# Signs of a sort's merges over partitions: from VectorE to ScalarE, with a stage's last exchange in two halves

## What was changed

The multiplication by the signs leaves VectorE. ScalarE does it in place, bank by bank, as an activation `Copy` with a scale per partition, and counts `before_turn` up. Its upper copy of bank b - 2 stands behind the signs of bank b in its program. The last exchange of the stage before (distance 1, stages 0 to 6) is made over two halves of 1024 columns each, and each half counts `half_ready`. For n = 1 the keys lie in `key_b`, so TensorE turns from `key_b` there.

```diff
             for n in range(1, PART_BITS + 1):
                 turned_before = 2 * (n - 1) * banks
-                for b in range(banks):
-                    dist = 1 << (n - 1)
-                    act.wait_ge(after_turn, turned_before + b + 1)
-                    nc.scalar.copy(upper[:, bank(b, BANK // 2)].rearrange("p (m d) -> p m d", d=dist),
-                                   turned[:, bank(b)].rearrange("p (m t d) -> p m t d", t=2, d=dist)[:, :, 1, :]
-                                   ).then_inc(upper_ready, 1)
+                dist = 1 << (n - 1)
+                of = key_a if n > 1 else key_b
+                for b in range(banks + 2):
+                    if b < banks:
+                        act.wait_ge(half_ready, 2 * (n - 1) + b // 2 + 1)
+                        nc.scalar.activation(of[:, bank(b)], of[:, bank(b)], ACT.Copy, scale=turn[:, n:n + 1]
+                                             ).then_inc(before_turn, 1)
+                    if b >= 2:
+                        act.wait_ge(after_turn, turned_before + b - 2 + 1)
+                        nc.scalar.copy(upper[:, bank(b - 2, BANK // 2)].rearrange("p (m d) -> p m d", d=dist),
+                                       turned[:, bank(b - 2)].rearrange("p (m t d) -> p m t d", t=2, d=dist)[:, :, 1, :]
+                                       ).then_inc(upper_ready, 1)
...
                             if way == 0:
-                                out, inp = turned[:, c * P:(c + 1) * P], key_a[:, c * P:(c + 1) * P]
+                                of = key_a if n else key_b
+                                out, inp = turned[:, c * P:(c + 1) * P], of[:, c * P:(c + 1) * P]
...
+            def exchange_halves(to, of, dist):
+
+                for h in range(2):
+                    cols = bank(h, COLS // 2)
+                    a = pairs(of[:, cols], dist)
+                    compare(pairs(to[:, cols], dist), a[LOW], a[HIGH], LOW, HIGH).then_inc(half_ready, 1)
...
-                    for b in range(banks):
-                        v.tensor_scalar(key_a[:, bank(b)], at[:, bank(b)], turn[:, n:n + 1], None, ALU.mult
-                                        ).then_inc(before_turn, 1)
+                    assert at is (key_a if n > 1 else key_b)
...
                     if at is turned:
                         exchange_turned_back(to, n)
+                    elif j or n == PART_BITS:
+                        exchange(to, at, 1 << j)
                     else:
-                        exchange(to, at, 1 << j)
+                        exchange_halves(to, at, 1 << j)
```

More of the change, by code:

```diff
@@ L188, in weights_and_sort @@
         step = m.sem("step")
+        half_ready = m.sem("half_ready")
         before_turn = m.sem("before_turn")
```

## What the kernel has to compute

```python
def gat_conv(x, src, dst, W, att_src, att_dst, bias, heads):
    h = (x @ W).reshape(N, heads, Fout)
    a_s = jnp.einsum('nhc,hc->nh', h, att_src)
    a_d = jnp.einsum('nhc,hc->nh', h, att_dst)
    e = jax.nn.leaky_relu(a_s[src] + a_d[dst], NEG_SLOPE)
    m = jax.lax.stop_gradient(jax.ops.segment_max(e, dst, num_segments=N))
    ex = jnp.exp(e - m[dst])
    denom = jax.ops.segment_sum(ex, dst, num_segments=N)
    alpha = ex / (denom[dst] + 1e-16)
    msg = h[src] * alpha[:, :, None]
    out = jax.ops.segment_sum(msg, dst, num_segments=N)
    return out.reshape(N, heads * Fout) + bias
...
g = jax.nn.elu(gat_conv(service_emb, src, dst, W1, att_src1, att_dst1, b1, heads=2))
g = gat_conv(g, src, dst, W2, att_src2, att_dst2, b2, heads=1)
ctx = g[context_idx].reshape(B, -1)
return jnp.concatenate([user_emb[user_idx], ctx], axis=1) @ fc_w + fc_b
```

## The kernel as it stood

| | before |
|---|---|
| median of 3 runs | 3403.25 us (3399.05 to 3404.44) |
| profiled execution | 3403.65 us, span 3401.8 us |
| VectorE busy in the span | 2567.2 us (75%) |
| TensorE busy | 2000.0 us (59%) |
| GpSimd busy | 1838.3 us (54%) |
| ScalarE busy | 160.6 us (5%) |
| stretch 176.3 to 456.6 us (the seven stages), VectorE busy | 267.77 of 280.30 us |
| same stretch, TensorE / ScalarE busy | 48.30 / 18.62 us |
| same stretch, granted TensorE clock | 0.55 of full speed |

### One profiled run, no edit

How to read it: one execution, slowest core, us unless ns; L and a number is a source line. 1 busy time by engine, 2 the same in 40 slices (tenths; PEclk the granted TensorE clock), 3 DMA queues, 4 the chain that set the end, 5 groups by cost and what they waited for, 6 DMA issues and landing times. The chain is left out here.

```text
span 3401.8 us, 54962 instructions
## 1 busy us (share of the span) xinstructions
PE 2000.0 (59%) x8022; PEld 1192.0 (35%) x8023; DVE 2567.2 (75%) x6016; ACT 160.6 (5%) x437; POOL 1838.3 (54%) x1910
## 2 busy tenths in 40 slices
PE   1221113765665555666666665555665346999999
PEld 1211111222322222333333332222333125888887
DVE  9999988877887777888878887777777455555554
ACT  0000003000000000000000000000000000100000
POOL 1420047677777777777777777777772754300000
PEclk6555555887878777777877777777777667999999
DMA  2100022111222222122222222212210118845544
GB/s 96 42 1 0 0 63 41 28 31 31 34 33 33 32 32 32 32 32 32 32 32 32 33 32 32 32 32 32 32 22 13 28 19 200 240 194 230 238 187 191
DMA packets 119585, 213.00 MB, mean 63 GB/s; under 512 B 73016, under 2 KB 76254, under 8 KB 106650
## 3 DMA queue, kind: packets, MB, share of 16 engines
q0 software_dynamic: 60416, 63.72, 13.5%
q1 hardware_dynamic: 40020, 124.18, 9.5%
q10 hardware_dynamic: 18752, 21.50, 2.0%
HBM read 94.69 MB, written 113.19 MB: 61 GB/s over the span
## 5 line engine op out<-in xcount | busy, mean ns | idle before, releaser
L1444 POOL DMA_INDIRECT layer_fetched<-table,graph_rows_now x1742 | 1678.4, 964 | 594.7 <-issue 530.9
L1534 PE MATMUL layer_ps_sums<-layer_onehot,layer_fetched 128*65 128x256 f32 (+1 forms) x3584 | 1172.3, 436 | 289.6 <-DVE layer_onehot L1726 228.1
L1726 DVE SCALAR_TENSOR_TENSOR layer_onehot<-layer_ps_weights,layer_places_now,layer_weights_now 128x256 f32<-128x256 f32 (+1 forms) x1792 | 826.0, 464 | 35.2 <-issue 34.2
L1714 DVE TENSOR_TENSOR graph_acc<-graph_acc,layer_ps_sums 65x256 f32 (+1 forms) x1792 | 716.8, 400 | 53.8 <-PE layer_ps_sums L1534 33.5
L1534 PEld LDWEIGHTS layer_ps_sums<-layer_onehot,layer_fetched 128*65 128x65 f32 x3584 | 439.9, 153 | 902.0 <-DVE layer_onehot L1726 837.7
L1958 DVE TENSOR_TENSOR dense_results<-dense_ps,dense_fc_b 128x500 f32<-128x500 f32 x400 | 271.2, 678 | 250.6 <-PE dense_ps L2013 250.6
L2013 PE MATMUL dense_ps<-dense_w_high,dense_x_low 128*128 128x500 f32 x800 | 311.9, 390 | 0.0
L2013 PE MATMUL dense_ps<-dense_w_low,dense_x_high 128*128 128x500 f32 x800 | 311.1, 389 | 0.0
L2013 PE MATMUL dense_ps<-dense_w_high,dense_x_high 128*128 128x500 f32 x800 | 311.1, 389 | 0.0
L1513 PE MATMUL layer_ps_scores<-all_ident,layer_fetched 128*64 128x128 f32 (+1 forms) x112 | 29.1, 408 | 310.9 <-DMA layer_fetched<-table,graph_rows_now 291.7
L1637 DVE TENSOR_TENSOR layer_top<-layer_ps_scores,graph_marks 64x256 f32<-64x256 f32 (+1 forms) x30 | 11.9, 396 | 228.1 <-PE layer_ps_scores L1513 228.1
(11 more groups left out here) (335 smaller groups left out, 1876.5 us busy)
## 6 DMA issues: line engine op xcount, KB each, us to landing
out<-dense_results SPq DMA_DIRECT2D x80, 1250.0 KB, 4.4
layer_fetched<-table SPq DMA_DIRECT2D x4096, 0.3 KB
layer_fetched<-table ACTq DMA_DIRECT2D x2304, 0.3 KB
layer_fetched<-table,graph_rows_now POOLq DMA_INDIRECT x1742, 2.5
dense_raw<-in_L_rec_fc_w ACTq DMA_DIRECT2D x4, 2500.0 KB, 12.5
dense_fc_b<-in_L_rec_fc_b ACTq DMA_DIRECT2D x5, 1250.0 KB, 13.7
table<-sort_table SPq DMA_DIRECT2D x1, 3369.1 KB
sort_nodes<-in_L_rec_service_emb SPq DMA_DIRECT2D x1, 3125.0 KB
```

What stands on the lines that cost most here:

```text
L1444: nc.gpsimd.indirect_dma_start(fetched[:, r, :], None, table, bass.IndirectOffsetOnAxis(ap=rows_now[:, r:r + 1], axis=0)).then_inc(landed[ ...
L1534: nc.tensor.matmul(ps_sum[r % SLOTS][0:LOADS, 0:heads * P], fetched[:, half * rows + r, 0:LOADS], onehot[:, r % SLOTS].rearrange("p h c -> ...
L1714: v.tensor_tensor(to, to, ps_sum[q % SLOTS][0:LOADS, 0:heads * P].rearrange("p (h c) -> p h c", h=heads), ALU.add).then_inc(added, 1)
L1726: v.scalar_tensor_tensor(out=onehot[:, r % SLOTS, :, :], in0=lane_close.unsqueeze(1).to_broadcast([P, heads, P]), scalar=places_now[:, r:r ...
```

## Timing with the edit

About level: a run takes 0.17% less time than it did.

The changed kernel took 3395.31 us (median of 20 runs) against 3400.73 us for the kernel before in the same set (20 runs): ratio 0.9983, 95% interval 0.9977 to 0.9990, 5.8 us less by the ratio. Two more sets of the same kernel, 11 runs each, gave 3399.84 us against 3402.02 us (0.9991, 0.9982 to 1.0000) and 3397.16 us against 3400.96 us (0.9988, 0.9979 to 0.9997). By medians it is 2 to 5 us faster in these sets, and the second interval reaches no change. One of the 20 runs of the changed kernel took 3521.12 us at a mean granted clock of 0.645, where the others had 0.77, and the ratio leaves it out.

A forecast was written before the change was run, and what follows sets the result against it. TensorE was taken to set the pace once its first turn starts. A gain of 0.9 to 1.0 us at each of seven turns made 6.6 us, arriving whole: 3396.6 us, with a range of 3392.0 to 3400.5 us.

The forecast's parts named there:

- Bottleneck at the turn: In each turn, TensorE's 16 turns take 3.67 us and set the pace, with ScalarE's signs and upper copies keeping it fed.
- VectorE's saved multiplications give nothing more: On VectorE, the removed sign multiplications, 1.67 us each time, mostly overlapped the turns and so add no further gain.
- The first turn 0.96 us sooner: From last exchange to TensorE's first turn: 1.98 us instead of 2.94 us, with a bank's signs on ScalarE costing 0.59 us.
- Seven times the same gain, 6.6 us: Over the sort's seven turns, the whole gain of 0.9 to 1.0 us each reaches the last compare, 6.6 us in all.
- The gain arrives whole at the end: After the sort, nothing can start without its keys, so the whole gain reaches the kernel's end: about 3396.6 us.
- The way to a slower kernel: ScalarE signs at 1.2 us a bank make the fourth bank's compare 1.0 us later, about 3410.6 us; chance of slower 0.04.

## Afterwards

### Why the prediction was right, and where a step of it was off

**Main cause.** The sort is shorter, and the kernel with it, because TensorE's first turn of each of the seven merges over partitions starts 2.11 us after the last exchange begins, no longer 2.94 us: the first half of the exchange is handed on while VectorE makes the second. In the trace the sort is 5.1 us shorter (302.86 us against 307.94 us), and the kernel took 3395.31 us against 3400.73 us (0.9983, 0.9977 to 0.9990). With the exchange made whole again and the signs left on ScalarE, the first turn started at 3.23 us, the sort took 1.9 us more than before and the kernel 3401.38 us against 3402.02 us, no gain. With the halves kept and the signs put back on VectorE, a turn still ended 0.66 us sooner, and the kernel took 3395.49 us, less than the 3399.84 us of the changed kernel in the same set of runs. What the runs show is the cause of the shorter sort. How much of the kernel's own gain is the sort they leave open, as equal code behind the sort took 2940.6 to 2946.1 us from trace to trace.

**Bottleneck at the turn: right.** The prediction said that TensorE's 16 turns of 3.67 us set the pace once the first has started and that ScalarE, which does the signs and the copies of the upper halves in order, keeps it fed. The changed kernel's turns run 3.67 us in one piece, and the next exchange follows 4.91 us after the first turn in both kernels.

**VectorE's saved multiplications give nothing more: right.** VectorE's busy time fell by 11.9 us, and the kernel with this relief but with the last exchange made whole had a sort 1.9 us longer and gained nothing.

**The first turn 0.96 us sooner: too much, 0.83 us.** This is the term that was mis-sized. The prediction took a bank's signs on ScalarE to cost what a copy out of PSUM costs, 0.59 us; they took 0.716 us. Measured apart at 500 columns, the scale per partition adds 94 to 106 ns and reading from SBUF 35 to 47 ns. Over seven turns 0.13 us each are 0.9 us.

**Seven times the same gain, 6.6 us: too much, 5.1 us.** Besides the above, the sum took TensorE's pace as given. At seven times 0.83 us the sort would have gained 5.8 us; the other 0.7 us went to the clock. Before, TensorE was granted full speed for a part of four sets of 16 turns, those of the stages n = 1, 3 and 4 and the turning back of n = 2 (0.55 to 0.72 in the mean of their stretches, 3.14 to 3.50 us a set), and in the changed kernel the same four had 0.50 to 0.54, where a set takes 3.67 us. That this belongs to the change is not shown: the kernel before was traced once, and three traces of the changed kernel, in which the clock rose at other places each time, have sorts of 302.27, 302.86 and 303.36 us.

**The gain arrives whole at the end: not refuted, but not shown either.** The gains by medians were 5.4, 2.2 and 3.8 us in three sets, whose intervals (3.4 to 7.8, 0 to 6, 1 to 7 us) all hold the sort's 5.1 us. What follows the sort is equal code and took 2945.2 us before and 2941.6, 2946.1 and 2943.2 us in the changed kernel's three traces; the graph layers' indirect fetches were busy 1673.7 to 1678.4 us in them. In part the number was luck: the time of 3395.31 us lies close to the forecast of 3396.6 us partly because the kernel before took 3400.73 us in that set and not the 3403.25 us that the forecast started from; the gain itself was smaller than the 6.6 us forecast in all three sets.

**The way to a slower kernel: did not come.** The prediction's rival had ScalarE hold TensorE up and needed 1.2 us for a bank's signs there; they took 0.716 us.

### What to carry to other kernels

When two engines hand work over in banks, count from the start of the producer's last pass to the consumer's first instruction; splitting that pass pays per hand-over, while moving work off the busiest engine pays nothing where another one sets the pace: here 0.83 us a turn with both, 0.66 us with the split alone, a first turn 0.29 us later with the move alone. Try the simpler half of a change by itself: the split alone made a kernel that was 4.4 and 3.0 us faster than the one with both, in two sets of runs. Take the cost of a moved operation from a row with the same operands, since a scale per partition and a source in SBUF made a 512-column operation a fifth longer than the copy out of PSUM (0.716 against 0.586 us). And judge a gain of 0.15% in its own stage, since later code that is the same may move by as much.

### What the runs showed of the hardware

- The same set of 16 turns (transposes of 128 x 128 keys) took 1.97 us at a granted clock of 1.00 and 3.66 us at 0.50, in two traces of the same changed kernel (the return of n = 1, in the first and the third set). The two rows, of the first set and then of the third (length of the stretch, then TensorE's busy time and, behind those of the other engines, its granted clock):

```profile
180.70:183.00 2.30, 1.97 (x16) 1.74 (x16) 0.89 (x2) 1.17 (x2) 1.69 (x3) 1.00 0.03 4
```

```profile
180.70:184.40 3.70, 3.66 (x16) 3.26 (x16) 1.29 (x2) 1.17 (x2) 2.79 (x4) 0.50 0.03 3
```

- 1742 indirect fetches of equal shape were busy 1669.7 to 1678.4 us in eight traces, and the stretch from the first to the last moved roughly with them: 2308.4 us at 1669.7 us, 2313.9 us at 1678.4 us. What makes the difference was not found.
